# Sparse-attention block with a feed-forward stage: the order in which the query groups of a batch are taken

## The edit

The query groups of a batch are taken in the order 1, 2, 3, 0 instead of 0, 1, 2, 3. All loops, buffer slots and semaphore counts follow from this tuple; two mask buffers, which are sized by the widest group that uses each, swap their sizes.

```diff
-ORDER = (0, 1, 2, 3)
+ORDER = (1, 2, 3, 0)
```

## What the kernel has to compute

```python
B, S, D, H, DK, HI, DI, K = 2, 2048, 256, 16, 16, 4, 64, 128
qi = (x @ w_qi.T).reshape(b, s, HI, DI); ki = x @ w_ki.T; wi = x @ w_wi.T
dots = jnp.einsum('bthd,bsd->bths', qi, ki)
idx_scores = (jax.nn.relu(dots) * wi[:, :, :, None]).sum(axis=2)
masked_scores = jnp.where(causal[None], -jnp.inf, idx_scores)
_, top_idx = jax.lax.top_k(masked_scores, K)
allow = ...                                  # True at top_idx
scores = jnp.einsum('bthd,bshd->bhts', q, k) / jnp.sqrt(jnp.float32(DK))
scores = jnp.where(allow[:, None], scores, -jnp.inf)
out = jnp.einsum('bhts,bshd->bthd', jax.nn.softmax(scores, axis=-1), v)
```

## Where the time went without the edit

| | |
|---|---|
| time, median of three runs | 2449.01 us (2444.07 to 2453.35) |
| span of the profiled execution | 2459.4 us |
| PE (TensorE matmul) busy | 1888.0 us, 77% |
| ACT (ScalarE) busy | 1550.7 us, 63% |
| DVE (VectorE) busy | 1389.4 us, 56% |
| POOL (GpSimd) busy | 590.8 us, 24% |

### One profiled run, no edit

How to read it: one execution, slowest core, us unless ns; L and a number is a source line. 1 busy time by engine, 2 the same in 40 slices (tenths; PEclk the granted TensorE clock), 3 DMA queues, 4 the chain that set the end, 5 groups by cost and what they waited for, 6 DMA issues and landing times. The chain is left out here.

```text
span 2459.4 us, 28328 instructions
## 1 busy us (share of the span) xinstructions
PE 1888.0 (77%) x9164; PEld 712.3 (29%) x9164; DVE 1389.4 (56%) x3176; ACT 1550.7 (63%) x2876; POOL 590.8 (24%) x738
## 2 busy tenths in 40 slices
PE   3834677778888789995834777878888789995997
PEld 2511122222322223333511222222322223333333
DVE  4506688677788780004416687778788770005445
ACT  1318888777677845662328888677788836663443
POOL 2603333333334000002613343334334000000000
PEclk9965688898899999997965687898899999997998
DMA  2782001100200000002881002000200000002002
GB/s 67 130 145 30 15 3 22 29 3 3 36 11 1 1 1 18 1 1 68 156 131 18 14 5 28 21 3 3 38 9 1 1 2 18 1 1 87 0 1 69
DMA packets 77565, 73.19 MB, mean 30 GB/s; under 512 B 6960, under 2 KB 74800, under 8 KB 77408
## 3 DMA queue, kind: packets, MB, share of 16 engines
q1 hardware_dynamic: 77408, 71.29, 15.4%
HBM read 45.52 MB, written 25.17 MB: 29 GB/s over the span
## 5 line engine op out<-in xcount | busy, mean ns | idle before, releaser
L821 ACT ACTIVATE prob<-ring 128x1024 f32<-128x1024 f32 (+3 forms) x640 | 552.3, 891 | 366.8 <-PE ring L953 366.2
L677 DVE CUSTOM_DVE_ANT_0 work<-ring,work 128x1024 bf16<-128x1024 f32 (+7 forms) x768 | 667.0, 909 | 163.0 <-PE ring L1014 159.6
L952 PE MATMUL ring<-Q,K 99*128 99x512 bf16 (+3 forms) x1280 | 465.2, 372 | 79.4 <-ACT prob L821 32.9
L1014 PE MATMUL ring<-K,Q 96*128 96x512 bf16 (+3 forms) x1280 | 376.0, 387 | 144.8 <-DVE mx L677 45.9
L953 PE MATMUL ring<-maskT,hide 128*128 128x512 fp8e4 (+3 forms) x1280 | 461.3, 369 | 0.0
L786 POOL TENSOR_TENSOR sc<-sc,relu 128x512 f32<-128x512 f32 (+3 forms) x234 | 262.6, 1122 | 477.9 <-DVE relu L666 356.6
L966 PE MATMUL pO<-prob,V 128*32 128x512 f32 (+3 forms) x2560 | 315.6, 568 | 19.3 <-ACT prob L821 19.3
L896 ACT ACTIVATE unread<-sc,small 128x256 fp8e4<-128x256 f32 (+14 forms) x240 | 301.2, 1255 | 7.8
L952 PEld LDWEIGHTS ring<-Q,K 99*128 99x128 bf16 x1280 | 130.9, 103 | 368.8 <-ACT prob L821 159.2
L1014 PEld LDWEIGHTS ring<-K,Q 96*128 96x128 bf16 x1280 | 93.9, 101 | 486.0 <-DVE mx L677 188.6
L942 PE MATMUL ring<-kiT,qi_t 64*128 64x512 f32 (+3 forms) x624 | 190.1, 693 | 42.9 <-DMA qi_t<-qi_scratch 18.6
(11 more groups left out here) (163 smaller groups left out, 2197.7 us busy)
## 6 DMA issues: line engine op xcount, KB each, us to landing
qk_parts<-stage SPq DMA_DIRECT2D x16, 768.0 KB, 7.6
K<-qk_parts SPq DMA_DIRECT2D x48, 256.0 KB, 11.2
Q<-qk_parts SPq DMA_DIRECT2D x48, 256.0 KB, 10.9
xn<-x_dram SPq DMA_DIRECT2D x8, 512.0 KB, 6.4
qi_scratch<-qi SPq DMA_DIRECT2D x8, 512.0 KB, 9.2
xg<-x_dram SPq DMA_DIRECT2D x8, 512.0 KB, 3.9
x_scratch<-xg SPq DMA_DIRECT2D x8, 512.0 KB, 2.9
x<-x_scratch SPq DMA_DIRECT2D x8, 512.0 KB, 5.6
```

Of the source, the lines that this page charges most:

```text
L677: dve.tensor_tensor_reduce(out=junk[:, c % 2, 0:w], in0=view(key, w), in1=bias[:, k * PW:k * PW + w], scale=1.0, scalar=-3.0e38, op0=ALU.a ...
L821: act.activation(prob[:, (2 * n + p) % 4, :, c0:GW], ring[slot][:, :, c0:GW], ACT.Exp, scale=float(DK) ** -0.5).then_inc(taken["exp"], 1)
L952: pe.matmul(r[:, a, c0:GW], K99[:, h, j * P:(j + 1) * P], Q99[st.side(g)][:, h, c0:GW], start=True, stop=False)
L1014: mm = pe.matmul(r[:, c // 512, 0:cw], Q99[st.side(g)][0:KR, h, t * P:(t + 1) * P], K99[0:KR, h, k * PW + c:k * PW + c + cw], start=True, ...
```

## Forecast, written ahead of the run

It took the counts, choice and maxima chain to pace the first two stages and TensorE the last. Losses of 40 and 45 us less 73 gained made 12 us lost per batch, 24 in two: 2470 us, range 2395 to 2530.

## Timing with the edit

New time over old: 1.0117, so slower.

The kernel takes 2483.54 us (median of four runs, 2476.56 to 2489.96) against 2451.18 us before (with a fourth run, so not quite the 2449.01 us above): ratio 1.0117, 95% interval 1.0078 to 1.0157, so it is about 32 us, or 16 us per batch, slower. The profiled execution has a span of 2481.0 us (2459.4 before). The one before was longer than all four timed runs of its kernel, so the two traces show only some 22 of the 32 us.

The account below looks back on a forecast made before the run.

Parts of the forecast that it names:

- a gain at the start of a batch: Start, choosing for group 1 alone: 180 us instead of 253 for the two old stages, 73 us gained per batch.
- the two losses at its end: End of a batch: 40 us lost in attention of group 3, 45 us in attention of group 0 alone.
- group 3's attention: Stage now beside choosing for group 0: 177 going to 217 us, about 20 us more matmuls, ScalarE about level with TensorE.
- the overlooked stage: Choosing for group 2 beside attention of group 1, one of two middle pairings: claimed to stay as it is.
- the first tile's dots and counts: Start of a batch, 640-wide tile: exposed for 40 us, from a 33 us unit and some 10 us of dots.
- the four units: Units of group 1 after the first tile: 140 us, from 149 less about 10 for the missing attention.
- the pace: Old first two stages: chain of ScalarE counts, VectorE choice and maxima sets it, 22 to 33 us per tile.
- Attention of group 0 alone: End of a batch: about 30 us of matmuls plus handovers of four short units, 45 us lost.
- The other side: Group 0's choice hidden, group 3's stage near 190 us, start 165: some 30 us gained per batch, about 2390; faster 0.30.

## Afterwards

### Why the prediction was right

The forecast was 24 us slower, 2470 us; measured were 2483.54 us against 2451.18, 32 us slower. The direction and the mechanism held: a gain at the start of a batch that is a little smaller than the two losses at its end. One term, group 3's attention, was too small, and one stage was overlooked. By the traces a batch got 11 us longer where 12 were forecast, but that closeness is partly luck: the stage of group 3's attention lost 12 us more than forecast, and the start, 6 us better, and the overlooked stage, 11 us better, made up for it.

**The main cause.** Group 0's choice was moved from the start of a batch, where most of it ran beside other chains, into the stage in which TensorE was already busy for 174 of 177 us. There it costs more. With the counts and 15 of 16 heads' maxima of group 0 left out, the old order falls by 42 us (2415.97 us) and the new one by 71 us (2412.17 us), and the two orders then stand level: ratios to the kernel before of 0.9840 (0.9805 to 0.9875) and 0.9835 (0.9809 to 0.9861). The interval of this comparison is some 11 us to either side; in the traces a batch takes 924 and 923 us to the end of its last matmul. The difference between the two prices, 29 us (30 by the ratios), is about the whole loss of 32. Most of it is the twelve counting passes per tile: with these alone left out the two orders are nearly level as well, 0.9914 (0.9891 to 0.9938) and 0.9925 (0.9901 to 0.9948). They cost 12 us of a batch's first stage in the old order and 22 us of the stage with group 3's attention in the new one. At the start the counts delay only the choice that they lead to. Beside attention they stand between exponentials in ScalarE's one queue, and TensorE waits 17 us for late exponentials; without the counts those waits are gone.

A second piece of work became dearer by as much. The new order starts with tile 4 (the first of group 1, 640 keys wide), whose counts have no TensorE work beside them: TensorE waits 42.7 us for that tile's choice, and with these counts left out the kernel took 2440.33 us, 43 us less. In the old order TensorE did not wait for this choice at all. So the loss of 32 us is what is left of larger gains and losses, and the first of these two costs is about as large as it and the second larger; the price of tile 4's counts in the old order was not measured.

**The start.** The prediction said that the start would gain 73 us, as four units of group 1 and the exposed counts of the first tile replace two stages. It gained 79 (253.0 to 174.5 us). Its two parts were off in opposite ways: the first tile's dots and counts were put at 40 us, but TensorE gets past the wait for that tile's choice only 52 us after the first dots; the four units were put at 140 us and took the other 122. What it said of the pace, that the chain of counts, choice and maxima sets it, was too simple: with the counts of tiles 1 to 3 left out in the old order, the first stage fell by 12 of 107 us only. In that stage, without the counts, TensorE is still busy for 49 us at a granted clock of 0.50 and waits 12.5 us for the load of Q, 9.5 for the index queries and 9.7 for the parts of the maxima from VectorE. The estimate came near because it was taken from the lengths of units, and not from that chain.

**Attention of group 3.** Predicted were 40 us lost, about 20 of them TensorE's added matmuls and the rest for ScalarE, which comes level with TensorE; measured were 52.5 (183.1 to 235.6). This is the mis-sized term. The counts cost 22 us and the maxima 11; with both left out, 20 us over the old stage remain. In the trace without either, TensorE is busy for 187 us there against 176 in attention of group 3 alone (dots, mask turns, some matmuls at the lower clock). It waits 7.0 us for the load of Q, which belongs to a group's first unit of choosing, and 4.5 us for ScalarE's copies of the maxima, where attention alone has a wait of 2.9 us for another copy. The prediction had no term for these waits. The 20 us that were expected of the maxima before they were left out came from busy time, which counts too much: their 64 products are shown as 19.7 us busy in the new kernel, but a matmul of 256 columns, shown as 0.27 us long, has the next one start 0.11 us after it. At such distances (0.06 to 0.22 us from 128 to 512 columns) the 60 that were left out come to an estimated 8 us.

**Attention of group 0 alone.** Predicted were 45 us, about 30 of matmuls and 15 of handovers; it takes 46, but TensorE is busy for 39 of the first batch's 45 us and idles for 6. That the sum is right is luck.

**The middle.** The prediction said that the two middle pairings stay as they are. The first of them, choosing for group 2 beside attention of group 1, fell from 235 to 224 us. In the old order its first unit also does the output projection of group 0, which had been attended before it, and waits for group 2's Q; in the new order no group comes before it, and group 2 is the second of the order, whose Q is loaded early. The trace before shows the projection at 430.02 (3.69 us) and a 2.17 us wait for Q behind it in that unit, which takes 61 us there and 54 after (between the starts of the threshold searches, 430.57 to 491.26 and 350.84 to 404.74). The projection and the load are not saved: the last stages of the new order have them. What makes up the rest of the 11 us was not followed up; the granted clock is 0.87 before and 0.90 after.

**The other side.** The prediction gave 2390 us for the case in which TensorE's queue hides group 0's choice and group 3's stage stays near 190 us. The stage comes to 203 us even with the counts and nearly all maxima left out, and the start took 174.5 us, not 165, so that case was not in reach.

### What to carry to other kernels

Work moved beside a stage in which one engine is full is not free because the other engines have room: what it puts into the queue of the engine that feeds the full one delays that feed, instruction by instruction, and here 49 us of ScalarE work that fitted into its idle time cost 22. Work that comes first in a new order can stand exposed: the first tile's counts, for which nothing waited before, cost 22 us of a batch. Price such a move at both ends by leaving the work out in the old place and in the new one; a chain that looks like the pace of a stage may be one of several equal chains, and taking it away then brings little. Short matmuls are priced by the distance between their starts, since their busy times overlap.

### What the runs showed of the hardware

Waits of TensorE can cost more than their length. In the new kernel the wait for the load of Q, and a shorter one for VectorE, are followed by score matmuls at 1.2 GHz, the lower of the two clocks:

```profile
849.22 0.38 PE L952 MATMUL ring<-Q,K 99*128 99x512 bf16 x1
849.44 0.38 PE L953 MATMUL ring<-maskT,hide 128*128 128x512 fp8e4 x1
855.88 0.29 PE L1014 MATMUL ring<-K,Q 96*128 96x128 bf16 x1 [6.06 <-DMA Q<-qk_parts]
857.79 0.61 PE L952 MATMUL ring<-Q,K 99*128 99x512 bf16 x1 [1.63 <-DVE xg L713]
858.19 0.63 PE L953 MATMUL ring<-maskT,hide 128*128 128x512 fp8e4 x1
858.62 0.63 PE L952 MATMUL ring<-Q,K 99*128 99x512 bf16 x1
```

Ahead of the wait they start 0.22 us apart, after it 0.43 us apart, at a granted clock of 0.50 from 857.8 to 860.3 us. The Trainium skill, "TensorE: Matmul & The Clock Gate", section "Wait — 56ns, not 53.3ns?", gives 215.7 ns at 2.4 GHz and 426.7 ns at 1.2 GHz for 512 columns back to back; the trace agrees with both, 0.22 and 0.43 us. Shorter waits are followed by the same at the boundaries of units: from 905 to 911 us TensorE is busy for 3.26 of 6 us, with waits of 1.51 us for exponentials and 1.24 us for a copy by ScalarE, and the matmuls from 911.01 start 0.43 us apart, at a granted clock of 0.50 from 911 to 915 us. With the counts of tiles 1 to 3 left out in the new order, TensorE idled 16 us less in the stage of group 3's attention and was also busy 7 us less (201.5 to 194.8 us), at a granted clock of 0.97 instead of 0.94.
